# One Bm product and one down block placed between the kept_hi and the kept_lo products of a gated recurrence with a quantized FFN

## The edit

In each phase of the main loop, down block 5 of tile p-5 goes from behind the kept_lo products of step 0 to between the kept_hi and the kept_lo products of that step. The first of the four Bm products of tile p+1 goes from behind step 3 to between the kept_hi and the kept_lo products of step 2. No operation is added or taken away, and the lists of the other engines stay as they are. The end of the program, behind the main loop, is unchanged.

```diff
                 hi_products(p, 0)
+                down_block(p - 5, 5)
                 lo_products(p, 0)
                 prepare(p, 0)
-                for n in range(5, 8):
+                for n in range(6, 8):
                     down_block(p - 5, n)
...
                 hi_products(p, 2)
+                bm_product(p + 1, 0)
                 lo_products(p, 2)
...
                 inner_product(p - 2, wgate_q, g_bank, g_done, 1, 0)
-                for n in range(0, 3):
+                for n in range(1, 3):
                     bm_product(p + 1, n)
```

## What the kernel has to compute

```python
def step(carry, xs):                       # 256 steps, one after the other, batch 16, D = 256
    r, state = carry
    r = decay * r + kt * vt
    retained = (qt * r).reshape(B, D)
    inp = retained @ Wi.T + bi
    gate = sigmoid(inp @ Wg.T + bg)
    blended = gate * state + (1.0 - gate) * inp
    state = tanh(blended @ A.T + inp @ Bm.T)
    out = state @ Wo.T + bo
...
x = x + recurrence(layernorm(x), ctx, ctx, ...)
y = layernorm(x)                           # then an FFN, ternary weights, activations rounded to 8 bits
x = x + bitlinear(silu(bitlinear(y, w_gate)) * bitlinear(y, w_up), w_down)
```

## The kernel as it stood

| | |
|---|---|
| time, median of 3 runs | 390.38 us (390.36 to 390.79) |
| profiled execution: its time, its span | 391.82 us, 390.0 us |
| granted TensorE clock, mean | 0.996 |
| busy share: TensorE, VectorE, ScalarE, GpSimd | 97%, 88%, 66%, 53% |
| chain that ended last, by engine | PE 87%, DVE 5%, ACT 2%, issue 2%, POOL 2% |
| one tile, step 2 to step 2 (200.07 to 211.07 us) | 11.0 us |
| eight kept products, start to the next start (208.39 to 208.60 us) | 0.21 us |
| one down block, start to the next start (212.49 to 212.60 us) | 0.11 us |
| three Bm products, start to the next start (213.13 to 213.80 us) | 0.67 us |

### Its profile

How to read it: one execution, slowest core, us unless ns; L and a number is a source line. 1 busy time by engine, 2 the same in 40 slices (tenths; PEclk the granted TensorE clock), 3 DMA queues, 4 the chain that set the end, 5 groups by cost and what they waited for, 6 DMA issues and landing times.

```text
span 390.0 us, 16741 instructions
## 1 busy us (share of the span) xinstructions
PE 378.0 (97%) x5961; PEld 330.8 (85%) x5961; DVE 341.3 (88%) x1316; ACT 259.3 (66%) x694; POOL 206.1 (53%) x676
## 2 busy tenths in 40 slices
PE   6999999999999999999999999999999999999985
PEld 3798888999898989999889999999999898998642
DVE  5558898999899999999999999999999999977985
ACT  2568676676676766766767666766777666766653
POOL 3255565565555655655555655655555555644320
PEclk9989999999999999999999999999999999999999
DMA  7901112234342222333332323343432423210331
GB/s 268 393 30 44 42 43 44 57 82 82 85 82 64 76 50 65 85 84 83 82 83 66 70 52 67 84 82 85 82 84 67 64 53 42 58 42 16 44 82 40
DMA packets 51922, 30.30 MB, mean 78 GB/s; under 512 B 34304, under 2 KB 50816, under 8 KB 51456
## 3 DMA queue, kind: packets, MB, share of 16 engines
q1 hardware_dynamic: 50976, 27.93, 29.5%
q10 hardware_dynamic: 864, 1.31, 1.0%
HBM read 17.17 MB, written 4.19 MB: 55 GB/s over the span
## 4 chain that ended last, share of the span: by engine, by line
PE 87%; DVE 5%; ACT 2%; issue 2%; POOL 2%; DMA 1%; POOLq 0%; DVEq 0%; SPq 0%; ACTq 0%
PE z_bank L1209 27%; PE z_bank L1259 15%; PE front L1252 7%; PE front L1239 7%; PE down_bank L1381 7%; PE z_bank L1293 7%; PE u_bank L1338 7%; PE g_bank L1338 7%; PE front L1304 2%; PE g_bank L1316 1%; DMA ctx_in<-ctx_t 1%; PE g_bank L1323 1%; ACT abs_junk L560 1%; ACT state L436 1%; POOL kept_lo L242 1%
## 5 line engine op out<-in xcount | busy, mean ns | idle before, releaser
L234 POOL TENSOR_TENSOR kept<-state,scaled_gate 128x32 f32<-128x32 f32 x220 | 59.2, 269 | 125.3 <-ACT state L436 124.1
L436 ACT ACTIVATE state<-z_bank 128x32 f32<-128x32 f32 x256 | 50.5, 197 | 95.1 <-PE z_bank L1209 91.2
L1209 PEld LDWEIGHTS z_bank<-kept_hi,a_part 128*128 128x128 f16 x2040 | 83.0, 96 | 22.3 <-DVE kept_hi L774 8.8
L1209 PE MATMUL z_bank<-kept_lo,a_part 128*128 128x16 f16 x2040 | 90.4, 170 | 1.2 <-POOL kept_lo L242 0.5
L1209 PE MATMUL z_bank<-kept_hi,a_part 128*128 128x16 f16 x2040 | 89.3, 170 | 1.5 <-DVE kept_hi L774 1.2
L1209 PEld LDWEIGHTS z_bank<-kept_lo,a_part 128*128 128x128 f16 x2040 | 68.8, 96 | 7.9 <-POOL kept_lo L242 1.6
L242 POOL TENSOR_TENSOR kept_lo<-kept,kept_hi 128x32 f16<-128x32 f32 x220 | 54.4, 247 | 28.4 <-DVE kept_hi L774 15.5
L774 DVE TENSOR_TENSOR kept_hi<-state,scaled_gate 128x32 f16<-128x32 f32 x255 | 49.0, 192 | 17.8 <-ACT state L436 14.8
L1381 PE MATMUL down_bank<-w_q,hq_t 128*128 128x256 bf16 x256 | 55.6, 271 | 0.6 <-ACT hq_t L539 0.5
L512 ACT ACTIVATE silu<-g_bank,gu_step 128x512 f32<-128x512 f32 x64 | 43.9, 687 | 13.7 <-PE g_bank L1338 12.7
L912 DVE TENSOR_TENSOR h<-silu,u_bank 128x256 f32<-128x256 f32 x120 | 49.7, 416 | 0.2
(11 more groups left out here) (110 smaller groups left out, 732.9 us busy)
## 6 DMA issues: line engine op xcount, KB each, us to landing
x_in<-x SPq DMA_DIRECT2D x32, 128.0 KB, 2.2
ctx_in<-ctx_t SPq DMA_DIRECT2D x32, 128.0 KB, 2.4
x_res<-x SPq DMA_DIRECT2D x32, 128.0 KB, 2.1
out<-x_out SPq DMA_DIRECT2D x32, 128.0 KB, 1.7
w_f<-w_gate SPq DMA_DIRECT2D x1, 1024.0 KB, 7.9
w_f<-w_up SPq DMA_DIRECT2D x1, 1024.0 KB, 9.4
w_f<-w_down SPq DMA_DIRECT2D x1, 1024.0 KB, 11.3
hq_t<-hq SPq DMA_TRANSPOSE x30, 3.3
```

Source lines behind the costliest of these rows:

```text
L234: ops.tensor_tensor(kept[:, :, :], state_before(eng, tile, s), scaled_gate[tile % 2][:, :, s, :], ALU.mult).then_inc(kept_done[s], 1)
L436: nc.scalar.activation(state[tile % 2][:, :, s, :], z[tile % 2][:, :, s, :], ACT.Tanh, scale=z_scale).then_inc(state_done[s], 1)
L1209: last = nc.tensor.matmul(z[tile % 2][:, n, s, :], a_part[part][:, k, n * P:(n + 1) * P], kept_part[:, k, :], start=False, stop=True, skip ...
```

## Measured

Run time went up by 0.75%.

With the change the kernel takes 393.65 us (median of 6 runs), before it 390.56 us (6 runs beside them): a ratio of 1.0075, 95% interval 1.0055 to 1.0095. It is slower by 3.1 us.

The account below looks back on a forecast made before the run. The prediction took the loop of products, Tanh, kept_hi, kept and kept_lo to bound the kernel. Step 2's 0.10 us less step 4's 0.09 gave +0.01 us per tile, 0.3 in all: 390.7 us, range 387.6 to 392.6.

Parts of the forecast that it names:

- What set the pace: Each step's four-engine loop sets the pace, not TensorE's stream; the stream's saving of nearly 6 us over 28 tiles isn't expected.
- The down block: Step 0: its 0.11 us goes into a 0.09 us hole; step 1 products stay put, as VectorE's scan delays kept_lo.
- What step 4 gives back: Step 4: with 0.22 us less TensorE work ahead, slack before kept_lo's weight loads closes, returning about 0.09 us per tile.
- The Bm product's length: Step 2: a 0.22 us product in a 0.12 us hole makes kept_lo's products and the new state 0.10 us later.
- The rival that VectorE's work moves up and the gaps are really filled: Steps 0 and 1: VectorE's work moves up with the earlier products, about 385 us; chance given for faster, 0.33.

## Looking back

### Why the prediction of no change was wrong

The prediction said 390.7 us, practically the time before; the kernel took 393.65 us, slower by 0.75%.

**What set the pace was read rightly.** The prediction held that each step's loop (products on TensorE, Tanh on ScalarE, kept_hi on VectorE, kept_lo on GpSimd) sets the pace, though TensorE was 97% busy, and that filling TensorE's waits would not bring the nearly 6 us of its stream. In the kernel before, the weights for the kept_lo products began to load 0.05 us after kept_lo was ready in seven of the eight steps (0.13 at step 4; medians of 26 tiles), so there kept_lo set the start of its products. When the Bm product was put into step 2 and replaced there by one f16 product of 128 columns, 0.22 us of TensorE work behind step 3 fell away in each of 29 tiles, 6.4 us in all, and the kernel gained 1.7 us (388.98 against 390.65); at step 4 the weights then loaded 0.05 us after kept_lo too, so its slack was used up.

**The down block: right.** It was expected to fill a wait of 0.09 us at step 0 that comes back at step 1, where VectorE's scan delays kept_hi and with it kept_lo. With the down block moved alone the kernel took 390.45 us against 390.65, and the distance between the two sets of products went from 0.21 to 0.28 us at step 1. In that trace the kept_lo products of step 1 came 0.04 us sooner after those of step 0, and 0.03 of it was lost again from step 7 to step 0 and from step 1 to step 2.

**What step 4 gives back: right.** About 0.09 us was expected; from the kept_lo products of step 3 to those of step 4 the traces have 1.408 us before and 1.313 after.

**The Bm product's length: the step that failed.** The prediction put 0.22 us for the Bm product against a gap of 0.12 us at step 2 and had the state 0.10 us late. The 0.22 was taken from three Bm products behind a 512-column product. Between the 16-column kept products the Bm product stood for 0.31 us (210.69 to 211.00), and the distance between the two sets of kept products went from 0.33 to 0.51 us. From the kept_lo products of step 1 to those of step 2 the time grew by 0.20 us instead of 0.10. So the sum per tile was not 0.10 - 0.09 but 0.20 - 0.10, about +0.10 us; thirteen tiles took 142.71 us before and 144.08 after, 0.105 us a tile. The prediction counted 28 tiles; the Bm product is moved in thirty, and over these the traces show 2.83 us more.

**The main cause of the slower kernel** is thus the one Bm product in step 2: moved alone it gave 394.64 us against 390.65, the whole loss. It is long there because of what stands ahead of it: with the 512-column product of w_up put between at the same step, the Bm product stood for 0.22 us again, and the whole gap measured 0.21 + 0.21 + 0.22 = 0.64 us.

That its f32 weight load is what shows there is read from the traces and not tested apart. The Bm product runs as two matmuls, and the extra time is all in the first: from its start to the second's it took 0.19 us behind the 16-column products and 0.11 behind the 512-column one, while the second took 0.11 in both. Its weight load, 0.19 us long, began 0.02 us ahead of it in the one case (210.67 and 210.69) and 0.21 us ahead in the other (214.36 and 214.57). The traces have a case between: in the kernel before, the f32 products of the candidate's part behind a 128-column f16 product, whose first matmul took 0.16 us with its load begun 0.05 us ahead. A load longer than the matmul ahead of it is not enough by itself, as the f16 loads took 96 ns each and the kept products still started every 26 ns.

The Trainium skill, page "TensorE: Matmul & The Clock Gate", section "Weight-path perf modes — Fast Weight Load (FWL) and DoubleRow", says that the fast weight load is on for 128 weights of a type other than f32. The trace agrees in the lengths, 96 ns for an f16 load against 190 for an f32 one; whether that mode is what makes the difference, no run here shows.

The rival that VectorE's work moves up and the gaps are really filled (about 385 us) did not come: the gap of step 0 was filled, and the wait moved to step 1. VectorE's scan began 0.17 us after the kept_lo products of step 0 before (208.39 to 208.56) and 0.16 us after (207.84 to 208.00), so it did not move up.

### What to carry to other kernels

In this kernel a wait of the busiest engine inside the recurrence was worth nothing by itself: what was put there had to be no longer than the wait, and what it freed elsewhere counted only up to the slack of the next input there. Take the length of the moved work from where it will stand: here an f32 product behind narrow matmuls was longer than the same product behind a wide one (0.31 against 0.22 us), and the difference was the whole outcome.

### What the runs showed of the hardware that was not expected

- The same f32 product of 128 x 128 weights and 128 columns stood for 0.22 us behind a 512-column bf16 matmul and for 0.31 us behind 16-column f16 matmuls. A bf16 down block of 256 columns stood for 0.11 us behind the same 16-column matmuls, as elsewhere, so its weight load added nothing. With a 512-column product moved from behind step 2 to ahead of its Bm product, the f32 gate product came to stand behind the 16-column products, and its first matmul took 0.19 us there too.
- The profiled executions differ in the start of the program: the first output product came at 30.33 us in the profile before and at 27.70 after. The mean granted clock up to 44 us was 0.96 before and 1.00 after; the profile with the Bm product alone, at a granted clock of 1.00 up to 44 us, reached it at 30.30 us, so the clock is not shown to be the reason.
